# Cross-attention block on one core: start-up schedule rearranged (third chunk's rows earlier, late value projections in the first core stage, first pairs' maxima by transfer, second chunk's scores one step ahead)

## The chip, the cores and the metric

The kernel runs on one core of one Trainium2 chip. The metric is the device time of one execution in microseconds. Three timed executions of the kernel before gave 369.19, 369.12 and 360.27 us (median 369.12). The profiled execution took 359.56 us, and its profile spans 357.7 us.

## The reference

One cross-attention layer with a feed-forward part, float32, batch 4, 1024 query rows, 77 context rows, width 256, 16 heads of 16, hidden width 1024:

```
q  = layernorm(x)   @ Wq.T        kv = layernorm(ctx) @ Wkv.T  -> k, v per head
attn = softmax(q k^T / sqrt(16))  out = attn v
x  = x + out @ Wo.T + bo
h  = silu(x @ W1.T + b1)
x  = x + h @ W2.T + b2
```

## The kernel before

**Tiling.** The 4096 query rows are cut into 8 chunks of 512 (`C`), two for each batch. A chunk is named by a pair: FIRST is (0, 0), SECOND is (0, 1), THIRD is (1, 0). Matrix products that need float32 accuracy are made of three products of a high and a low part (`SPLITS`), so almost every operand exists twice, the high part written by ScalarE and the low part by VectorE.

**Stages of a chunk.** (1) Layer norm: VectorE takes statistics (`stats_of`, `mean_var`), GpSimd the reciprocal root (`norm`), VectorE scales (`normalise`); TensorE transposes (`turn_x`) and projects the queries (`project_q`). SP spreads the queries by transfer into `q_stack`. (2) Maxima: TensorE computes scores with the key matrix laid out block-diagonally (`scores`, or `scores_by_bank` for SECOND, which gives each of two banks to VectorE on its own), VectorE reduces each tile to the negated maximum (`find_max`), TensorE transposes the maxima (`turn_max`), VectorE copies them out (`turned_max`), and SP writes each pair of heads' two rows into rows 3 and 67 of `q_stack` (`send_max`), so that the next product subtracts them. (3) The "core": for each of eight pairs of heads TensorE computes the scores again, keys by queries (`pair_scores`), ScalarE exponentiates (`exps`), and for each two pairs TensorE multiplies with the values (`values`), whose interleaved columns of ones also give the sums. (4) Output projection, residual (`project_o`, `add_o`), transposition (`turn_x2`, `turned_x2`, `x2_lo`). (5) Feed-forward: eight `up_tile`s with silu, and eight `down_tile`s.

**Order.** There is no planner. Each engine's program is written out by hand and runs strictly in order; semaphores join the engines. From THIRD on, two routines `part1` and `part2` repeat per chunk (`phases`, a loop and an unrolled tail): part 1 interleaves the core of a chunk with the down tiles of the chunk before the last, part 2 interleaves up tiles with the queries and maxima of the next chunk. FIRST and SECOND have an order of their own, written out between line 1154 and line 1246 for TensorE, 563 to 637 for ScalarE, 839 to 882 for VectorE, 333 to 366 for SP, and 427 to 475 for GpSimd. The change touches this start-up alone, apart from the count that `pair_scores` waits for.

**What the change touches.** In FIRST and SECOND the maxima of pairs 0 and 1 (`SENT` = 2) are not sent by SP: `first_pairs` adds them by a second product with a column of the identity (line 1093). The values of batches 2 and 3 (`project_v(2)`, `project_v(3)`, line 1060) are projected after SECOND's core, beside the first up tiles, from copies that GpSimd made (`late_wv`, `late_ctx`). FIRST's rows `xs[0]` receive the bias `bo` in place (`add_bo`, line 409), and are read again by `add_o`; so the third chunk's rows are loaded into `xs[0]` (line 365) after FIRST's `add_o` has given both halves of `x2`. The scores of THIRD are issued in halves (one `t` at a time) between up tiles, and six idle transposes (`keep_busy`, line 1245) stand ahead of its `turn_max`. ScalarE fetches the silu table (line 546) ahead of copying the turned x2 (line 514).

Of the kernel before, what the change touches and what calls it, by code (L numbers as in the profile page):

```python
# [24 lines left out]
P = 128  # L25
# [39 lines left out]
def upto(c, n, k=0):  # L65

    i, u = c
    return i * (2 * n) + (n * u + k)


def build(nc, x, ctx_in, wqT, wkvT, woT, w1T, w2T, params, bo_d, b2_d, out):
# [4 lines left out]
    with es:  # L76
# [65 lines left out]
        LAST = ((NC - 1) // 2, (NC - 1) % 2)  # L142
        xn_flat = xn[:, :, :].rearrange("p q d -> p (q d)")
        last_o, last_inv = xn_flat[:, 0:C], xn_flat[:, C:2 * C]

        def packed(c, t):

# [103 lines left out]
        def _(sp):  # L251
# [93 lines left out]
                sp.wait_ge(S["q_lo_ready"], t + 1)  # L345
                stack_queries(sp, 1, 1, t)
            sp.wait_ge(S["mt_ready"], upto(FIRST, 1, 1))
            for g in range(SENT, NP):
                send_max(FIRST, g)

            sp.wait_ge(S["q_hi_ready"], upto(SECOND, KT, KT))
# [6 lines left out]
            for g in range(SENT, NP):  # L358
                send_max(SECOND, g)

            sp.wait_ge(S["w2_lo_ready"], 1)
            gather_o(SECOND, 0)
            gather_o(SECOND, 1)
            sp.wait_ge(S["x2_ready"], upto(FIRST, 2, 2))
            sp.dma_start(xs[0][:], x_d[2]).then_inc(x_loaded[0], 16)
            part2(SECOND, THIRD, FIRST, True)

            phases(sp, part1, part2)
# [5 lines left out]
        def _(pool):  # L374
# [30 lines left out]
            def add_bo(c):  # L405

                pool.wait_ge(S["xn_ready"], upto(c, QT, QT))
                _, u = c
                pool.tensor_tensor(xs[u][:], xs[u][:], bo_row[:].unsqueeze(1).broadcast_to([P, QT, D]),
                                   ALU.add).then_inc(S["xbo_ready"], 1)  # L410

            def lo(dst, raw, hi, ready, done):
# [27 lines left out]
            choose_keys(0)  # L440
            lo(wo[1][:], wo_raw, f32(wo[0][:]), "wo_hi_ready", "wo_lo_ready")
            pool.wait_ge(S["rows_loaded"], 32)
            add_bo(FIRST)
            add_bo(SECOND)
            lo(w2[1][:], w2_raw, f32(w2[0][:]), "w2_hi_ready", "w2_lo_ready")
# [21 lines left out]

            pool.wait_ge(S["s_ps"], upto(SECOND, QT * KT, QT * KT))
            spread_keys(1)
            pool.wait_ge(S["st_ps"], upto(SECOND, NP, NP))  # L470
            choose_keys(1)
            part2(SECOND, THIRD, FIRST, True)
            norm(THIRD)
            pool.wait_ge(S["h_lo_ready"], 2)
            add_bo(THIRD)

            phases(pool, part1, part2)
# [2 lines left out]
        def _(act):  # L480
# [66 lines left out]

            def projected_v(b):
                act.wait_ge(S["vd_ps"], b + 1)
                act.activation(v_all[:, b, :], (PROJ[b - 2] if b >= 2 else AB_BANKS[b])[0:NK, 0:D], ACT.Copy).then_inc(S["v_ready"], 1)  # L550

            def exps(core, g):
                act.wait_ge(S["st_ps"], upto(core, NP, g + 1))
# [26 lines left out]
            for g in range(NP):  # L580
                if g == PTR - 1:
                    act.wait_ge(S["wo_lo_ready"], 1)
                exps(FIRST, g)
            act.wait_ge(S["o_raw_ready"], upto(FIRST, QT, 2))
            for j in (2, 3):
                act.wait_ge(S["pv_ps"], upto(FIRST, QT, j + 1))
                act.activation(o_raw[:, j, :], BANK[AB[j % 2]], ACT.Copy).then_inc(S["o_raw_ready"], 1)
            for g in range(NP):
                exps(SECOND, g)
                if g == 3:  # L590
                    for k in range(KT):
                        act.wait_ge(S["at_ps"], k + 1)
                        act.activation(xt[0][:, k, :], CD_BANKS[k], ACT.Copy).then_inc(S["o_hi_ready"], 1)
            fetch_silu()
            turned_x2(FIRST, CD_BANKS)

            def part1(core, down, nxt, prev):
                if core is None:
# [22 lines left out]
            act.wait_ge(S["w1_lo_ready"], 1)  # L621
            act.wait_ge(S["w2_lo_ready"], 1)
            silu_of(FIRST, 0)
            projected_v(2)
            silu_of(FIRST, 1)
            projected_v(3)
            silu_of(FIRST, 2)
            turned_hi(THIRD, TURNED)
            silu_of(FIRST, 3)
            queries_hi(THIRD, PROJ)  # L630
            act.wait_ge(S["pv_ps"], upto(SECOND, QT, QT))
            act.wait_ge(S["v_ready"], B)
            place_values(1)
            silu_of(FIRST, 4, 5)
            scaled_hi(SECOND, 0)
            silu_of(FIRST, 6, 7)
            scaled_hi(SECOND, 1)
# [25 lines left out]
        def _(dve):  # L663
# [122 lines left out]
            def add_o(c, banks):  # L786

                i, u = c
                if not known(c, FIRST):

                    dve.wait_ge(out_stored[u], i * 16)
                dve.wait_ge(S["xbo_ready"], upto(c, 1, 1))
                for s in range(2):
                    dve.wait_ge(S["op_ps"], upto(c, 2, s + 1))
                    q = slice(2 * s, 2 * s + 2)
                    dve.tensor_tensor(x2[u][:, q, :], banks[s].rearrange("p (q d) -> p q d", q=2),
                                      xs[u][:, q, :], ALU.add).then_inc(S["x2_ready"], 1)

            def o_lo(c, k):

# [54 lines left out]
            o_lo(FIRST, 0)  # L855
            o_lo(FIRST, 1)
            save_o(SECOND, 1)
            add_o(FIRST, CD_BANKS)
            save_o(SECOND, 2)
            x2_lo(FIRST, CD_BANKS)  # L860
            stats_of(THIRD)
            mean_var(THIRD)
            save_o(SECOND, 3)
            invert_sums(SECOND, 0)
            dve.wait_ge(S["at_ps"], KT)
            normalise(THIRD)
            split_h(FIRST, 0)
            for k in range(KT):
                turned_lo(THIRD, TURNED, k)
            invert_sums(SECOND, 1)  # L870
            split_h(FIRST, 1)
            for t in range(KT):
                queries_lo(THIRD, PROJ, t)
            find_max(THIRD, 0)
            scale_o(SECOND, 0)
            find_max(THIRD, 1)
            o_lo(SECOND, 0)
            find_max(THIRD, 2)
            find_max(THIRD, 3)
            turned_max(THIRD, TURNED[0])  # L880
            scale_o(SECOND, 1)
            o_lo(SECOND, 1)

            def part1(core, down, nxt, prev):
                late = prev is not None
# [69 lines left out]
        def _(pe):  # L955
# [107 lines left out]
            def pair_scores(core, g):  # L1063

                if g % QPT == 0:
                    pe.wait_ge(q_stack_loaded[g // QPT], upto(core, Q_DMAS * 16, Q_DMAS * 16))
                if g == 0:
                    if core[1] == 0:
                        pe.wait_ge(S["k_stack_ready"], core[0] + 1)
                if g >= 2:  # L1070
                    pe.wait_ge(S["exp_ready"], upto(core, NP, g - 1))
                pe.wait_ge(max_row_loaded[g], upto(core if g >= SENT else step(core, -2), 16, 16))
                for e in range(2):
                    half = slice(HALF * e, HALF * e + HALF)
# [96 lines left out]
            turn_max(FIRST, BANK["B"])  # L1171
            project_q(SECOND, CD_BANKS, (1,), (1, 2))

            first_pairs(FIRST)
            scores_by_bank(SECOND, 0, 0)
            pair_scores(FIRST, 2)
            scores_by_bank(SECOND, 0, 1)
            pair_scores(FIRST, 3)
            values(FIRST, 0)
            scores_by_bank(SECOND, 1, 0)  # L1180
            pair_scores(FIRST, 4)
            scores_by_bank(SECOND, 1, 1)
            pair_scores(FIRST, 5)
            values(FIRST, 1)
            scores_by_bank(SECOND, 2, 0)
            pair_scores(FIRST, 6)
            scores_by_bank(SECOND, 2, 1)
            pair_scores(FIRST, 7)
            values(FIRST, 2)
            scores_by_bank(SECOND, 3, 0)  # L1190
            scores_by_bank(SECOND, 3, 1)
            values(FIRST, 3)
            turn_max(SECOND, BANK["C"])

            pe.wait_ge(S["exp_ready"], upto(FIRST, NP, NP))
            first_pairs(SECOND)
            pe.wait_ge(S["o_raw_ready"], upto(FIRST, QT, QT))
            turn_o(0)
            turn_o(1)
            pair_scores(SECOND, 2)  # L1200
# [15 lines left out]
            pair_scores(SECOND, 6)  # L1216
            project_o(FIRST, CD_BANKS, (1,))
            pair_scores(SECOND, 7)
            values(SECOND, 2)
            turn_x2(FIRST, CD_BANKS)  # L1220
            values(SECOND, 3)
            pe.wait_ge(S["exp_ready"], upto(SECOND, NP, NP))
            project_v(2, PROJ[0])
            up_tile(FIRST, 0)
            up_tile(FIRST, 1)
            project_v(3, PROJ[1])
            up_tile(FIRST, 2)
            turn_x(THIRD, TURNED, 0)
            turn_x(THIRD, TURNED, 1)
            up_tile(FIRST, 3)  # L1230
            pe.wait_ge(S["v_ready"], B)
            project_q(THIRD, PROJ)
            scores(THIRD, 0, True, (0,))
            up_tile(FIRST, 4)
            scores(THIRD, 0, True, (1,))
            scores(THIRD, 1, True, (0,))
            up_tile(FIRST, 5)
            scores(THIRD, 1, True, (1,))
            scores(THIRD, 2, True, (0,))
            up_tile(FIRST, 6)  # L1240
            scores(THIRD, 2, True, (1,))
            scores(THIRD, 3, True, (0,))
# [125 lines left out]
```

## Time and profile before

| | |
|---|---|
| timed executions | 369.19, 369.12, 360.27 us |
| profiled execution | 359.56 us |
| its span | 357.7 us |
| TensorE busy | 347.9 us, 97% of the span |
| VectorE, ScalarE, GpSimd busy | 240.8, 177.5, 77.1 us |
| chain that ended last | TensorE 85%, VectorE 7%, transfers 3%, ScalarE 2% |
| a repeated phase | 40.2 to 40.4 us between the first down tiles of two chunks |

An engine's busy time is the sum of its instructions' durations; "idle before" in a row names what the engine waited for last. Times at the head of a row are microseconds from the start of the span.

### The profile page before, as it was taken

The page shows a single profiled execution, that of the slowest core. Times are in us where ns is not written, and L with a number is a line of the kernel's source. Part 1 is how long each engine was busy: PE and PEld are TensorE (multiplying, and loading weights), DVE is VectorE, ACT ScalarE, POOL GpSimd, SP SyncE. Part 2 cuts the span into 40 slices and gives each one's busy share as a digit, 9 for nine tenths or more (in the row PEclk, how much of TensorE's full clock was granted, in tenths as well). Part 3 has the DMA queues.
Part 4 walks back from the last instruction along what each step waited for, and adds up shares of the span by engine and source line. Part 5 has one row for each costly group of instructions (what it writes and reads, how often), then busy time and mean ns, then how long its engine had stood idle before and what let it go on. Part 6 is the DMA issues. An engine that isn't in the chain of part 4 may idle for free.

```text
span 357.7 us, 6107 instructions
## 1 busy us (share of the span) xinstructions
PE 347.9 (97%) x2248; PEld 269.1 (75%) x2248; DVE 240.8 (67%) x422; ACT 177.5 (50%) x232; POOL 77.1 (22%) x63
## 2 busy tenths in 40 slices
PE   7989999999999999999999999999999999999997
PEld 7764355678668885788668895788668885789896
DVE  4996666887556893788666893788666881674451
ACT  6568475544565536644565536544545536431320
POOL 7479304110150005400150005400150020002000
PEclk9999999999999999999999999999999999999999
DMA  7861302370225410471225410470225500430101
GB/s 248 325 246 66 114 20 91 52 205 6 73 94 159 101 61 34 112 172 55 74 90 149 109 61 31 110 195 30 67 99 132 129 4 31 113 46 2 59 2 59
DMA packets 24837, 34.23 MB, mean 96 GB/s; under 512 B 5187, under 2 KB 13943, under 8 KB 24559
## 3 DMA queue, kind: packets, MB, share of 16 engines
q1 hardware_dynamic: 23776, 32.56, 31.0%
q10 hardware_dynamic: 1039, 1.37, 1.2%
q8 instruction: 14, 0.23, 0.3%
q14 instruction: 8, 0.07, 0.1%
HBM read 7.93 MB, written 4.19 MB: 34 GB/s over the span
## 4 chain that ended last, share of the span: by engine, by line
PE 85%; DVE 7%; DMA 3%; ACT 2%; issue 1%; POOL 1%; SPq 1%; DVEq 0%; POOLq 0%; ACTq 0%
PE ps L1261 25%; PE ps L1108 21%; PE ps L1122 8%; PE ps L1135 7%; PE ps L1075 5%; PE ps L991 5%; PE ps L984 5%; PE ps L957 5%; DVE neg_max L709 2%; PE ps L1278 2%; DMA o_raw<-in_ctx 1%; DMA h_full<-max_inv 1%; PE ps L1026 1%; DVE xt_lo L696 1%; DVE qt_lo L701 1%
## 5 line engine op out<-in xcount | busy, mean ns | idle before, releaser
L556 ACT ACTIVATE probs<-ps 77x1024 f32<-77x1024 f32 x64 | 62.1, 1017 | 56.1 <-PE ps L1075 54.4
L1261 PE MATMUL ps<-w_hi,h_hi 128*128 128x256 f32 x240 | 71.2, 296 | 0.3 <-issue 0.2
L613 ACT ACTIVATE h_full<-ps,par 128x512 f32<-128x512 f32 x64 | 43.7, 688 | 54.4 <-PE ps L1108 54.3
L1261 PE MATMUL ps<-w_hi,h_lo 128*128 128x256 f32 x240 | 67.5, 281 | 0.0
L1261 PE MATMUL ps<-w_lo,h_hi 128*128 128x256 f32 x240 | 67.4, 281 | 0.0
L1261 PEld LDWEIGHTS ps<-w_hi,h_hi 128*128 128x128 f32 x240 | 45.2, 188 | 18.7 <-issue 16.3
L709 DVE TENSOR_REDUCE neg_max<-ps 128x8 fp32r<-128x616 f32 x56 | 42.5, 793 | 9.4 <-PE ps L991 9.4
L1261 PEld LDWEIGHTS ps<-w_lo,h_hi 128*128 128x128 f32 x240 | 45.2, 188 | 0.0
L1261 PEld LDWEIGHTS ps<-w_hi,h_lo 128*128 128x128 f32 x240 | 45.2, 188 | 0.0
L1108 PE MATMUL ps<-x2t_hi,w_hi 128*128 128x512 f32 x128 | 41.0, 401 | 0.4 <-DVE x2t_lo L808 0.4
L1108 PE MATMUL ps<-x2t_hi,w_lo 128*128 128x512 f32 x128 | 40.1, 394 | 0.0
L1108 PE MATMUL ps<-x2t_lo,w_hi 128*128 128x512 f32 x128 | 40.1, 394 | 0.0
L767 DVE TENSOR_TENSOR h_lo<-h_full,h_hi 128x1024 fp32r<-128x1024 f32 x32 | 39.2, 1226 | 1.1
L765 DVE CAST h_hi<-h_full 128x1024 fp32r<-128x1024 f32 x32 | 22.0, 689 | 19.7 <-ACT h_full L613 19.7
L401 POOL TENSOR_TENSOR var_eps<-mv,eps 128x4 f32<-128x4 f32 x8 | 1.6, 203 | 151.0 <-DVE mv L685 151.0
L1122 PE MATMUL ps<-probs,v_ones 77*32 77x512 f32 x256 | 34.1, 605 | 0.0
L465 POOL TENSOR_TENSOR x<-x,b_row 128x1024 f32<-128x1024 f32 x8 | 19.3, 2417 | 62.4 <-PE ps L957 62.4
L991 PE MATMUL ps<-k_diag,qt_hi 128*128 128x308 f32 x128 | 27.9, 322 | 1.6 <-DVE neg_max L709 0.6
L991 PEld LDWEIGHTS ps<-k_diag,qt_hi 128*128 128x128 f32 x128 | 21.4, 188 | 10.1 <-DVE neg_max L826 3.9
L774 DVE COPY o_raw<-ps 128x512 f32<-128x512 f32 x30 | 20.0, 670 | 13.3 <-PE ps L1122 13.3
L1108 PEld LDWEIGHTS ps<-x2t_hi,w_lo 128*128 128x128 f32 x128 | 24.1, 188 | 5.6
L1108 PEld LDWEIGHTS ps<-x2t_lo,w_hi 128*128 128x128 f32 x128 | 24.1, 188 | 5.6
(114 smaller groups left out, 534.0 us busy)
## 6 DMA issues: line engine op xcount, KB each, us to landing
q_stack<-qt_hi SPq DMA_DIRECT2D x32, 256.0 KB, 2.4
x<-in_x SPq DMA_DIRECT2D x8, 512.0 KB, 3.3
q_stack<-qt_lo SPq DMA_DIRECT2D x16, 256.0 KB, 4.9
out<-x SPq DMA_DIRECT2D x7, 512.0 KB, 2.8
h_full<-o_raw SPq DMA_DIRECT2D x14, 128.0 KB, 2.6
h_full<-max_inv SPq DMA_DIRECT2D x7, 256.0 KB, 4.4
h_lo<-o_raw SPq DMA_DIRECT2D x12, 128.0 KB, 2.6
h_lo<-max_inv SPq DMA_DIRECT2D x6, 256.0 KB, 5.0
```

The costliest lines, as they stand in the source:

```text
L465: pool.tensor_tensor(x2[u][:], x2[u][:], b2_row[:].unsqueeze(1).broadcast_to([P, QT, D]), ALU.add).then_inc(S["x2b_ready"], 1)
L556: act.activation(probs[0:NK, g % PTR, :, :], PAIR[g % 2][0:NK], ACT.Exp, scale=SCALE).then_inc(S["exp_ready"], 1)
L613: act.activation(h_full[:, f, :], BANK[CD[f % 2]], ACT.Silu, bias=par[:, B1 + f:B1 + f + 1]).then_inc(S["h_full_ready"], 1)
L709: dve.tensor_reduce(neg_max[:, q, :].rearrange("p (a h) -> p a h", a=2)[:, :, QPT * t:QPT * t + QPT], PAIR[t][:, :, 0:HPT // 2 * NK].rearr ...
L765: dve.tensor_copy(h[0][:, t, :], h_full[:, t, :]).then_inc(S["h_hi_ready"], 1)
L767: dve.tensor_tensor(h[1][:, t, :], h_full[:, t, :], f32(h[0][:, t, :]), ALU.subtract).then_inc(S["h_lo_ready"], 1)
L774: dve.tensor_copy(o_raw[:, j, :], BANK[AB[j % 2]]).then_inc(S["o_raw_ready"], 1)
L991: return pe.matmul(bank[:, 0:HPT // 2 * NK], qt[0][:, t, q * P:(q + 1) * P], k_diag[:, t, HPT // 2 * a:HPT // 2 * (a + 1), :], start=True, ...
L1108: last = pe.matmul(BANK[CD[f % 2]], w1[w][:, k, f * P:(f + 1) * P], x2t[a][:, k, :], start=(n == 0 and k == 0), stop=(n == 2 and k == KT - 1))
L1122: last = pe.matmul(BANK[AB[j % 2]][32 * n:32 * n + 32, :], v_ones[:, 4 * j + n, :, :].rearrange("k d e -> k (d e)"), probs[0:NK, (2 * j + ...
L1135: last = pe.matmul(banks[s][:, q * D:(q + 1) * D], xt[a][:, k, (2 * s + q) * P:(2 * s + q + 1) * P], wo[w][:, k, :], start=(m == 0), stop= ...
L1261: last = pe.matmul(BANK[CD[s]][:, q * D:(q + 1) * D], h[a][:, f, (2 * s + q) * P:(2 * s + q + 1) * P], w2[w][:, f, :], start=(f == 0 and q ...
```

## The change

TensorE, FIRST's core: `first_pairs(FIRST)` goes; pairs 0 and 1 become ordinary `pair_scores`, whose maxima come by `send_max`. `project_v(2)` goes ahead of them, `project_v(3)` behind `values(FIRST, 3)`, both into bank A. Each `scores_by_bank(SECOND, ...)` stands one step earlier. `turn_x2(FIRST)` moves ahead of `values(SECOND, 2)`. THIRD's rows are turned after the first up tile, its scores are issued whole, and `keep_busy` goes. SP loads THIRD's rows once GpSimd has added the bias to FIRST's, which now goes into `x2[0]`. VectorE takes THIRD's statistics ahead of `add_o(FIRST)`. ScalarE copies the turned x2 ahead of the table.

```diff
+        def with_bo(c):
+            return x2[0] if known(c, FIRST) else xs[c[1]]
...  SP
-            for g in range(SENT, NP):
+            for g in range(NP):
                 send_max(FIRST, g)
...
             for g in range(SENT, NP):
                 send_max(SECOND, g)
+            sp.wait_ge(S["xbo_ready"], 1)
+            sp.dma_start(xs[0][:], x_d[2]).then_inc(x_loaded[0], 16)
             sp.wait_ge(S["w2_lo_ready"], 1)
             gather_o(SECOND, 0)
             gather_o(SECOND, 1)
-            sp.wait_ge(S["x2_ready"], upto(FIRST, 2, 2))
-            sp.dma_start(xs[0][:], x_d[2]).then_inc(x_loaded[0], 16)
...  GpSimd
-                pool.tensor_tensor(xs[u][:], xs[u][:], bo_row[:]...
+                pool.tensor_tensor(with_bo(c)[:], xs[u][:], bo_row[:]...
...
             pool.wait_ge(S["rows_loaded"], 32)
+            pool.wait_ge(S["late_ready"], 1)
+            pool.wait_ge(S["vd_ps"], 2)
             add_bo(FIRST)
...
             spread_keys(1)
+            norm(THIRD)
             pool.wait_ge(S["st_ps"], upto(SECOND, NP, NP))
             choose_keys(1)
             part2(SECOND, THIRD, FIRST, True)
-            norm(THIRD)
-            pool.wait_ge(S["h_lo_ready"], 2)
+            pool.wait_ge(S["h_lo_ready"], 1)
             add_bo(THIRD)
...  ScalarE
+                if g == 0:
+                    projected_v(2)
                 exps(FIRST, g)
...
+            projected_v(3)
             for g in range(NP):
                 exps(SECOND, g)
...
+            turned_x2(FIRST, CD_BANKS)
             fetch_silu()
-            turned_x2(FIRST, CD_BANKS)
...
             silu_of(FIRST, 0)
-            projected_v(2)
-            silu_of(FIRST, 1)
-            projected_v(3)
-            silu_of(FIRST, 2)
             turned_hi(THIRD, TURNED)
-            silu_of(FIRST, 3)
+            silu_of(FIRST, 1, 2)
             queries_hi(THIRD, PROJ)
...
-            silu_of(FIRST, 4, 5)
+            silu_of(FIRST, 3, 4, 5)
...  VectorE
-            add_o(FIRST, CD_BANKS)
-            save_o(SECOND, 2)
-            x2_lo(FIRST, CD_BANKS)
             stats_of(THIRD)
             mean_var(THIRD)
+            add_o(FIRST, CD_BANKS)
+            dve.wait_ge(S["at_ps"], KT)
+            normalise(THIRD)
+            x2_lo(FIRST, CD_BANKS)
+            save_o(SECOND, 2)
             save_o(SECOND, 3)
             invert_sums(SECOND, 0)
-            dve.wait_ge(S["at_ps"], KT)
-            normalise(THIRD)
-            split_h(FIRST, 0)
             for k in range(KT):
                 turned_lo(THIRD, TURNED, k)
+            split_h(FIRST, 0)
             invert_sums(SECOND, 1)
-            split_h(FIRST, 1)
...
             find_max(THIRD, 0)
+            find_max(THIRD, 1)
             scale_o(SECOND, 0)
-            find_max(THIRD, 1)
+            find_max(THIRD, 2)
             o_lo(SECOND, 0)
-            find_max(THIRD, 2)
             find_max(THIRD, 3)
...
             o_lo(SECOND, 1)
+            split_h(FIRST, 1)
...  TensorE
-                pe.wait_ge(max_row_loaded[g], upto(core if g >= SENT else step(core, -2), 16, 16))
+                pe.wait_ge(max_row_loaded[g], upto(core if g >= SENT or known(core, FIRST) else step(core, -1), 16, 16))
...
-            first_pairs(FIRST)
+            project_v(2, BANK["A"])
             scores_by_bank(SECOND, 0, 0)
+            pair_scores(FIRST, 0)
+            pair_scores(FIRST, 1)
+            scores_by_bank(SECOND, 0, 1)
             pair_scores(FIRST, 2)
-            scores_by_bank(SECOND, 0, 1)
+            scores_by_bank(SECOND, 1, 0)
             pair_scores(FIRST, 3)
+            pe.wait_ge(S["v_ready"], 3)
             values(FIRST, 0)
-            scores_by_bank(SECOND, 1, 0)
+            scores_by_bank(SECOND, 1, 1)
...          (and so on, each one step earlier, up to:)
             values(FIRST, 2)
-            scores_by_bank(SECOND, 3, 0)
             scores_by_bank(SECOND, 3, 1)
             values(FIRST, 3)
+            pe.wait_ge(S["o_raw_ready"], upto(FIRST, QT, 3))
+            project_v(3, BANK["A"])
             turn_max(SECOND, BANK["C"])
...
             pair_scores(SECOND, 7)
+            turn_x2(FIRST, CD_BANKS)
             values(SECOND, 2)
-            turn_x2(FIRST, CD_BANKS)
             values(SECOND, 3)
             pe.wait_ge(S["exp_ready"], upto(SECOND, NP, NP))
-            project_v(2, PROJ[0])
             up_tile(FIRST, 0)
-            up_tile(FIRST, 1)
-            project_v(3, PROJ[1])
-            up_tile(FIRST, 2)
             turn_x(THIRD, TURNED, 0)
             turn_x(THIRD, TURNED, 1)
+            up_tile(FIRST, 1)
+            up_tile(FIRST, 2)
+            project_q(THIRD, PROJ)
             up_tile(FIRST, 3)
-            pe.wait_ge(S["v_ready"], B)
-            project_q(THIRD, PROJ)
-            scores(THIRD, 0, True, (0,))
+            scores(THIRD, 0, True)
             up_tile(FIRST, 4)
-            scores(THIRD, 0, True, (1,))
-            scores(THIRD, 1, True, (0,))
+            scores(THIRD, 1, True)
...          (and so on: one whole scores behind each of up tiles 3 to 6)
             up_tile(FIRST, 7)
-            scores(THIRD, 3, True, (1,))
-            keep_busy(BANK["A"], 6)
             turn_max(THIRD, TURNED[0])
```

## Rows read from the trace of the kernel before

**Rows 1.** The page: TensorE's busy time, share of the span, instructions.
```profile
PE 347.9 (97%) x2248; PEld 269.1 (75%) x2248; DVE 240.8 (67%) x422; ACT 177.5 (50%) x232; POOL 77.1 (22%) x63
```
**Rows 2.** Busy by stretch: stretch, its length, PE, PEld, DVE, ACT, POOL, clock, DMA.
```profile
29.11:42.79 13.68, 12.93 (x70) 4.88 (x69) 9.14 (x20) 9.15 (x11) 8.69 (x3) 1.00 0.31 118
42.79:55.60 12.81, 12.62 (x93) 7.57 (x89) 6.86 (x15) 8.43 (x10) 1.54 (x2) 1.00 0.07 24
55.60:60.10 4.50, 4.10 (x30) 1.68 (x28) 2.45 (x5) 3.48 (x5) 3.03 (x2) 1.00 0.44 150
60.10:81.50 21.40, 20.34 (x99) 15.76 (x99) 18.30 (x33) 9.35 (x16) 3.65 (x4) 1.00 0.44 108
105.13:121.78 16.65, 16.61 (x82) 13.64 (x81) 12.14 (x18) 9.01 (x13) 0.00 (x0) 1.00 0.67 177
```
**Rows 3.** Timeline around FIRST's first pairs: start, length, engine, line, work, idle before.
```profile
28.95 2.77 SPq L305 DMA_DIRECT2D q_stack<-max_inv  x5
...
30.02 0.75 DVE L701 SCALAR_TENSOR_TENSOR qt_lo<-ps,q_bias,qt_hi 128x512 fp32r<-128x512 f32 x1 [0.44 <-ACT qt_hi L507]
...
30.52 1.93 ACT L556 ACTIVATE probs<-ps 77x1024 f32<-77x1024 f32 x2 [0.53 <-PE ps L1093]
...
30.83 0.55 PE L991 MATMUL ps<-k_diag,qt_hi 128*128 128x308 f32 x2
...
31.59 0.46 PE L1075 MATMUL ps<-q_stack,k_stack 64*77 64x512 f32 x2 [0.22 <-ACT probs L556]
```
**Rows 4.** Chain that ended last: start, length, engine, tile, line.
```profile
32.99 0.99 PE ps L1122 x8
...
34.90 0.79 PE ps L991 x2
...
63.16 0.86 PE ps L1060 x4
```
**Rows 5.** Waits between 24 and 60 us: for whom, total, times, longest.
```profile
PEld ps L991 <- DVE neg_max L826: 3.9, 9, 0.8
```
**Rows 6.** Timeline of SECOND's maxima: issue, then the first product that needs them.
```profile
43.94 3.17 SPq L305 DMA_DIRECT2D q_stack<-max_inv  x6
...
46.06 0.46 PE L1075 MATMUL ps<-q_stack,k_stack 64*77 64x512 f32 x2
```
**Rows 7.** The repeated-value transfers (line 279): issues, then their landing times.
```profile
L279 SPq DMA_DIRECT2D h_lo<-max_inv x6: 622/625/1493, 73.1 to 276.9; - x6
...
DMA to landing us min/median/max: 4.3/4.4/5.7
```
**Rows 8.** Timeline where SECOND's core ends.
```profile
55.32 0.69 DVE L796 TENSOR_TENSOR x<-ps,x 128x512 f32<-128x512 f32 x1 [1.25 <-PE ps L1135]
...
56.59 1.09 PE L957 MATMUL ps<-ident,x 128*128 128x128 f32 x8
...
56.75 1.28 ACT L546 ACT_TABLE_LOAD   x1
...
58.15 1.07 ACT L514 ACTIVATE x2t_hi<-ps 128x512 fp32r<-128x512 f32 x2
```
**Rows 9.** Timeline of the first up tiles: THIRD's statistics and normalising.
```profile
59.97 1.39 DVE L678 BATCH_NORM_STATS2 stats<-x 128x6 f32<-128x256 f32 x4
60.10 0.74 PE L1108 MATMUL ps<-x2t_hi,w_hi 128*128 128x512 f32 x2 [0.40 <-DVE x2t_lo L808]
...
61.40 0.38 DVE L685 BATCH_NORM_AGGREGATE mv<-stats 128x2 f32<-128x6 f32 x4
...
62.13 1.02 POOL L403 TENSOR_TENSOR rstd<-var_eps,neg_half 128x4 f32<-128x4 f32 x1
...
63.26 1.38 DVE L691 TENSOR_SCALAR xn<-x,mv,rstd 128x256 f32<-128x256 f32 x4 [0.46 <-POOL rstd L403]
```
**Rows 10.** Timeline ahead of THIRD's `turn_max`: the idle transposes.
```profile
80.13 0.82 PE L957 MATMUL ps<-ident 128*128 128x128 f32 x6
```
**Rows 11.** Landing times of the loads of rows in the repeated phases (line 287).
```profile
DMA to landing us min/median/max: 3.2/3.3/3.4
```

More of the change, by code:

```diff
@@ L408, in add_bo @@
                 _, u = c
-                pool.tensor_tensor(xs[u][:], xs[u][:], bo_row[:].unsqueeze(1).broadcast_to([P, QT, D]),
+                pool.tensor_tensor(with_bo(c)[:], xs[u][:], bo_row[:].unsqueeze(1).broadcast_to([P, QT, D]),
                                    ALU.add).then_inc(S["xbo_ready"], 1)
@@ L549, in projected_v @@
                 act.wait_ge(S["vd_ps"], b + 1)
-                act.activation(v_all[:, b, :], (PROJ[b - 2] if b >= 2 else AB_BANKS[b])[0:NK, 0:D], ACT.Copy).then_inc(S["v_ready"], 1)
+                act.activation(v_all[:, b, :], BANK["ABAA"[b]][0:NK, 0:D], ACT.Copy).then_inc(S["v_ready"], 1)
             def exps(core, g):
@@ L796, in add_o @@
                     dve.tensor_tensor(x2[u][:, q, :], banks[s].rearrange("p (q d) -> p q d", q=2),
-                                      xs[u][:, q, :], ALU.add).then_inc(S["x2_ready"], 1)
+                                      with_bo(c)[:, q, :], ALU.add).then_inc(S["x2_ready"], 1)
             def o_lo(c, k):
@@ L1172, in _ @@
             project_q(SECOND, CD_BANKS, (1,), (1, 2))
-            first_pairs(FIRST)
+            project_v(2, BANK["A"])
             scores_by_bank(SECOND, 0, 0)
+            pair_scores(FIRST, 0)
+            pair_scores(FIRST, 1)
+            scores_by_bank(SECOND, 0, 1)
             pair_scores(FIRST, 2)
-            scores_by_bank(SECOND, 0, 1)
+            scores_by_bank(SECOND, 1, 0)
             pair_scores(FIRST, 3)
+            pe.wait_ge(S["v_ready"], 3)
             values(FIRST, 0)
-            scores_by_bank(SECOND, 1, 0)
+            scores_by_bank(SECOND, 1, 1)
             pair_scores(FIRST, 4)
-            scores_by_bank(SECOND, 1, 1)
+            scores_by_bank(SECOND, 2, 0)
             pair_scores(FIRST, 5)
             values(FIRST, 1)
-            scores_by_bank(SECOND, 2, 0)
+            scores_by_bank(SECOND, 2, 1)
             pair_scores(FIRST, 6)
-            scores_by_bank(SECOND, 2, 1)
+            scores_by_bank(SECOND, 3, 0)
             pair_scores(FIRST, 7)
             values(FIRST, 2)
-            scores_by_bank(SECOND, 3, 0)
             scores_by_bank(SECOND, 3, 1)
             values(FIRST, 3)
+            pe.wait_ge(S["o_raw_ready"], upto(FIRST, QT, 3))
+            project_v(3, BANK["A"])
             turn_max(SECOND, BANK["C"])
@@ L1197, in _ @@
             pe.wait_ge(S["o_raw_ready"], upto(FIRST, QT, QT))
+            pe.wait_ge(S["v_ready"], B)
             turn_o(0)
@@ L1218, in _ @@
             pair_scores(SECOND, 7)
+            turn_x2(FIRST, CD_BANKS)
             values(SECOND, 2)
-            turn_x2(FIRST, CD_BANKS)
             values(SECOND, 3)
             pe.wait_ge(S["exp_ready"], upto(SECOND, NP, NP))
-            project_v(2, PROJ[0])
             up_tile(FIRST, 0)
-            up_tile(FIRST, 1)
-            project_v(3, PROJ[1])
-            up_tile(FIRST, 2)
             turn_x(THIRD, TURNED, 0)
             turn_x(THIRD, TURNED, 1)
+            up_tile(FIRST, 1)
+            up_tile(FIRST, 2)
+            project_q(THIRD, PROJ)
             up_tile(FIRST, 3)
-            pe.wait_ge(S["v_ready"], B)
-            project_q(THIRD, PROJ)
-            scores(THIRD, 0, True, (0,))
+            scores(THIRD, 0, True)
             up_tile(FIRST, 4)
-            scores(THIRD, 0, True, (1,))
-            scores(THIRD, 1, True, (0,))
+            scores(THIRD, 1, True)
             up_tile(FIRST, 5)
-            scores(THIRD, 1, True, (1,))
-            scores(THIRD, 2, True, (0,))
+            scores(THIRD, 2, True)
             up_tile(FIRST, 6)
-            scores(THIRD, 2, True, (1,))
-            scores(THIRD, 3, True, (0,))
+            scores(THIRD, 3, True)
             up_tile(FIRST, 7)
-            scores(THIRD, 3, True, (1,))
-            keep_busy(BANK["A"], 6)
             turn_max(THIRD, TURNED[0])
```

## The prediction

> **What bounds the kernel now.** The page first: TensorE is busy 97% of the span, so a change pays only if it takes work off TensorE or closes one of its gaps [rows 1]. The table by stretch shows where gaps are. A repeated stretch of up tiles, queries and scores has 16.61 us of TensorE in 16.65; its granted clock is 1.00, as in every stretch listed. The start-up is looser: 0.75 us idle in FIRST's core (29.11 to 42.79), 0.19 in SECOND's (to 55.60), 0.40 at its end (to 60.10) and 1.06 in the first up stretch (to 81.50) [rows 2]. More is hidden in busy time, since pipelined products look longer when the next weights wait: the weight loads for SECOND's scores waited 3.9 us in 9 places for VectorE's maxima [rows 5], and two such products took 0.79 us in the chain where 0.55 do [rows 3, 4]. All of the change lies before 81.50, the start of THIRD's first down tile, and the phases behind it have no slack; so the question is when that down tile starts.
>
> **FIRST's core, start.** Before, the added product of line 1093 frees ScalarE at 30.52 [rows 3]. After, TensorE is free at 29.18 (29.11, where pairs 0 and 1 began, and pipelining); `project_v(2)` costs 0.86 (its four products in the chain [rows 4]) and ends at 30.04. SECOND's first scores still wait for the low queries, which end near 30.7 [rows 3], and run 0.55 from 30.83, to 31.4. Now pair 0 needs its transferred maxima. They are issued at 28.95 [rows 3]. No landing time is shown for these small transfers. SECOND's, issued at 43.94, had landed when pair 2 began at 46.06, so at most 2.12 us [rows 6]; the lower end is nothing, the upper end the larger transfers of line 279 with up to 5.7 [rows 7]. I take 2.12 or less, the same kind of transfer: landed by 31.1, ahead of the scores' end. Pairs 0 and 1 cost what their first products cost before; exponentials begin at 31.8 instead of 30.52, **1.3 late**. Pair 2 waits for exponential 0 and pair 3 for exponential 1 (two in 1.93 us [rows 3]), so `values(FIRST, 0)` begins at 34.3 instead of 32.99. ScalarE's `projected_v(2)` falls into its idle time, and SP's two added sends (0.55 each, five in 2.77 us) delay the queries of SECOND by nothing, since these wait for pair 3 anyway.
>
> **FIRST's core, rest.** From `values(0)` to `turn_max` TensorE has 4 values of 0.99 [rows 4], 4 pairs of 0.46, 5 scores of 0.55 (six before), together 8.55, and `project_v(3)` of 0.86: 9.4. Each scores tile now has a pair or a values between it and the last, so most of VectorE's delay is covered; two save copies of o (0.6 each) now stand ahead of the maxima that the next tile needs and cost about 0.3 each. 34.3 + 9.4 + 0.6 gives `turn_max` at 44.35, against 42.79: **1.55 late**. Ends: 0.9 late if the copies cost nothing, 4.6 late if the first transfer took 5.7.
>
> **SECOND's core.** Order unchanged, 12.81 us [rows 2]: `values(SECOND, 2)` could start at 57.15. THIRD's rows are now loaded behind SP's sends for SECOND, issue 48.7; loads of rows landed in 3.2 to 3.4 [rows 11], so by 52.1. VectorE reaches the statistics at 53.9 and takes 1.39 and 0.38 for them [rows 9], to 55.5; the first half of `add_o` is 0.6 late, which its second half, waiting for TensorE until 56.85, absorbs. x2 is complete at 57.55. `turn_x2`, now ahead of `values(2)`, waits 0.4 and takes 1.0, the two values 2.0: the first up tile can start at 60.55. Must the low x2 be there? ScalarE turns to the copies at once instead of behind the table load of 1.28 us [rows 8]; the last copy ends at 59.3. VectorE normalises THIRD in 1.38 from 57.55 (GpSimd's root takes 1.02 [rows 9] plus its start, there by 57.1) and finishes the low parts at 60.25. So 60.55 stands, **0.45 later** than 60.10, with 0.3 of slack; the copy of `project_v(2)` that stood in front of the tile is what paid for it.
>
> The table load now runs from 59.3 to 60.6, under the first up tile, whose silu it would meet at 61.95. The Trainium skill ("ScalarE: Activation LUTs", What ACT_TABLE_LOAD costs) gives about 1.28 us for the load and 1.38 more for draining. This trace shows 1.28 and the next activation right behind it; by the page's sum silu would start at 61.95 as well, and the total would move by no more than 0.1.
>
> **Up tiles and THIRD's maxima.** The order becomes that of the repeated phase, whose stretch takes 16.65 us [rows 2]; inside this one stand also the eight transposes of `turn_x`, 1.0 (as x2's eight [rows 8]). I add 0.2 for waits. 60.55 + 17.85 = **78.4** for the first down tile, against 81.50. What went: the second `project_v` (0.86), `keep_busy` (0.8 [rows 10]), and 1.9 of waits for low parts and maxima. Cover is thin in one place: VectorE must turn the low rows (ready 64.6) before `project_q` at 65.8, and the low queries (70.0) before the scores at 70.0. GpSimd's added waits cost nothing: its copies and `project_v(1)` are done before it reaches `add_bo`. `split_h(FIRST, 1)` goes last, as in the repeated phase, and is wanted 9 us later.
>
> **Sum.** 81.5 − 78.4 = 3.1 us earlier, and the repeated phases carry it through: 359.56 − 3.1 = 356.5 for an execution like the profiled one. Of the timed runs the lowest, 360.27, lies 0.7 above the profiled one, while the median, 369.12, lies 9.6 above with nothing in this trace to account for it. I predict 357.0, between 359.56 − 3.1 and 360.27 − 3.1; a median like the one shown would be 366.0.
>
> **Rivals.** (A) *Late softmax eats the gain*: the first exponentials come 1.3 late, and if every later scores tile still waits for VectorE as before, and x2 arrives another 0.6 late, 1.5 to 2 of the 3.1 are lost: 358 to 358.5. For it: the 3.9 us of waits, and ScalarE's eight exponentials at 0.96 being close to TensorE's work. Against: tiles now lie over 1 us apart. Chance 0.22. (B) *The transfer is exposed*: pair 0 waits for row 3 of `q_stack`. From 2.45 us of landing on (28.95 to 31.4) each microsecond costs one; above 5.5 the kernel is slower than before. At 5.7, the longest row, it is 0.15 slower, 359.7, and more if SP's eight sends land one after another. Against: at most 2.12 in the row of the same kind. Chance 0.06. (C) *Nothing moves*: the freed waits reappear at THIRD's maxima, since VectorE was busy 18.3 of 21.4 us there; it does the same work in 17.85 us now, less statistics, normalising and one save copy that moved ahead (some 3.8). 14.5 in 17.85 leaves room. 359 to 360; chance 0.12. (D) *More than forecast*: refills hidden in busy time vanish as well, 354.8 to 355.5, chance 0.1. The forecast, 2.3 to 4 us less, has 0.5.
>
> **How the numbers follow.** The range must take in both levels at which the kernel before was timed: 354.8 to 367.0, the upper end being 369.1 less 2.1. The likeliest case's own range is 355.5 to 358. A difference under about 2%, 7 us, can't be told from no change in this kernel. No case reaches 7 us in like executions; removable idle and work in the whole start-up add up to about 5. So within 2% has 0.86, and I leave 0.1 for faster, mainly since the median shown stands 9.6 above the profile, and 0.04 for slower.
>
> **What would show it.** Right: exponentials of FIRST from about 31.8, pair 0 not waiting for a transfer, the first up tile near 60.5 after `values`, no waits over 0.3 up to `turn_max`, the first down tile near 78.4, later phases at 40.2 to 40.4. Wrong: pair 0 idle until after 31.6 and released by a transfer; statistics waiting for the load; an up tile released by the low x2; `project_q` by the low rows; a granted clock under 1.00 where `keep_busy` was.

## The result, and the profile after

The changed kernel took 356.81 us (median of four, 356.61 to 357.04); the kernel before took 364.69 (median of four: 369.19, 369.12, 360.27, 360.09). The executions of before at 368 to 370 for which a clock is on record all have a mean granted clock of 0.967 instead of 1.00; so every ratio and every time of a run below comes from executions with a clock of 0.99 or more, and like is compared with like. That ratio is **0.9903, 95% interval [0.9884, 0.9923]**: 3.4 us less, no difference by the bound of 2%. The 7.9 us between the two medians are no measure of the change: 364.69 is only the middle between two executions near 369 and two near 360. The profiled execution took 356.61 us, 2.95 less than that of before; its span is 354.8 us.

The page after, TensorE's line (answering [rows 1]):

```profile
PE 344.8 (97%) x2238; PEld 268.3 (76%) x2238; DVE 240.6 (68%) x422; ACT 177.8 (50%) x232; POOL 77.5 (22%) x63
```

Ten matmul records fewer and 3.1 us less busy: four added products and six idle transposes went. The table by stretch of the changed kernel, cut at the same events as [rows 2] (the columns are the same):

```profile
28.95:44.08 15.13, 13.41 (x73) 5.29 (x72) 9.43 (x20) 10.23 (x13) 9.66 (x4) 1.00 0.27 104
44.08:57.09 13.01, 12.81 (x90) 7.62 (x88) 8.45 (x23) 8.22 (x10) 2.04 (x3) 1.00 0.20 68
57.09:60.43 3.34, 2.94 (x27) 1.28 (x25) 3.34 (x8) 3.19 (x4) 2.40 (x2) 1.00 0.00 0
60.43:78.26 17.83, 17.79 (x92) 14.54 (x89) 13.66 (x20) 8.73 (x16) 3.25 (x2) 1.00 0.55 138
101.93:118.58 16.65, 16.61 (x81) 13.64 (x81) 12.13 (x18) 9.02 (x13) 0.00 (x0) 1.00 0.67 177
```

FIRST's core is 1.45 us longer than before, with more idle in it (1.72 against 0.75 us). SECOND's is 0.20 longer: its `turn_max`, now behind `project_v(3)`, took 0.59 us where it took 0.41 before. Its end is 1.2 shorter. The up stretch is 3.6 shorter and has 0.04 us of idle where there was 1.06; the repeated stretch is the same to the hundredth. The timeline of TensorE at the events that the prediction named:

```profile
28.95 1.03 PE L1066 MATMUL ps<-x 128*77 128x256 f32 x4
30.76 0.55 PE L997 MATMUL ps<-k_diag,qt_hi 128*128 128x308 f32 x2 [0.78 <-DVE qt_lo L707]
31.24 0.69 PE L1081 MATMUL ps<-q_stack,k_stack 64*77 64x512 f32 x4
...
34.12 1.06 PE L1128 MATMUL ps<-probs,v_ones 77*32 77x512 f32 x8
...
36.38 0.80 PE L997 MATMUL ps<-k_diag,qt_hi 128*128 128x308 f32 x2 [0.33 <-DVE neg_max L832]
...
44.08 0.59 PE L1032 MATMUL ps<-ident,neg_max 128*16 128x128 f32 x4
...
57.55 1.09 PE L963 MATMUL ps<-ident,x 128*128 128x128 f32 x8 [0.40 <-DVE x L802]
...
60.43 0.73 PE L1114 MATMUL ps<-x2t_hi,w_hi 128*128 128x512 f32 x2
...
77.95 0.41 PE L1032 MATMUL ps<-ident,neg_max 128*16 128x128 f32 x4
78.26 0.38 PE L1265 MATMUL ps<-w_hi,h_hi 128*128 128x256 f32 x1
```

Pairs 0 and 1 (31.24) run right behind the scores: no transfer is waited for. The one new large gap, 0.78 us, waits for SECOND's low queries, as foreseen between 30.04 and 30.83. The copies of o cost the gap at 36.38 (and one like it at 39.77), each 0.33 us, just over the 0.3 that the prediction gave as the most it would see there. From 60.43 to 77.95 no gap of TensorE stands in the timeline.

VectorE and ScalarE of the changed kernel, at the end of SECOND's core (compare [rows 8, 9]):

```profile
53.73 1.40 DVE L684 BATCH_NORM_STATS2 stats<-x 128x6 f32<-128x256 f32 x4
...
57.41 1.62 DVE L697 TENSOR_SCALAR xn<-x,mv,rstd 128x256 f32<-128x256 f32 x4
58.96 1.28 DVE L814 TENSOR_TENSOR x2t_lo<-ps,x2t_hi 128x512 fp32r<-128x512 f32 x2
```

```profile
58.24 1.08 ACT L521 ACTIVATE x2t_hi<-ps 128x512 fp32r<-128x512 f32 x2
59.34 1.28 ACT L553 ACT_TABLE_LOAD   x1
```

THIRD's rows are measured at 53.73, normalised by 59.0, and the low x2 is ready at 60.2, 0.2 ahead of TensorE.

### The profile page after: what moved, and what is told of

Read it like the earlier page. It is cut to its first block, busy times and chain, and to the rows that moved or that the text cites. A ratio compares the mean times of both kernels' runs of the same rounds, so it can differ in the third digit from the quotient of the medians.

```text
span 354.8 us, 6090 instructions
## 1 busy us (share of the span) xinstructions
PE 344.8 (97%) x2238; PEld 268.3 (76%) x2238; DVE 240.6 (68%) x422; ACT 177.8 (50%) x232; POOL 77.5 (22%) x63
## 4 chain that ended last, share of the span: by engine, by line
PE 86%; DVE 6%; DMA 5%; ACT 1%; issue 1%; POOL 1%; SPq 0%; DVEq 0%; ACTq 0%; POOLq 0%
PE ps L1265 26%; PE ps L1114 22%; PE ps L1128 9%; PE ps L1141 7%; PE ps L990 5%; PE ps L1081 5%; PE ps L997 5%; PE ps L963 5%; DMA x<-in_x 3%; PE ps L1282 2%; DMA h_full<-max_inv 1%; DVE neg_max L715 1%; PE ps L1032 1%; DVE o_raw L780 1%; DVE xt_lo L702 1%
## 5 line engine op out<-in xcount | busy, mean ns | idle before, releaser
L997 PE MATMUL ps<-k_diag,qt_hi 128*128 128x308 f32 x128 | 26.9, 319 | 2.1 <-DVE qt_lo L707 0.8
```

The lines of the kernel that those rows point to most:

```text
L997: return pe.matmul(bank[:, 0:HPT // 2 * NK], qt[0][:, t, q * P:(q + 1) * P], k_diag[:, t, HPT // 2 * a:HPT // 2 * (a + 1), :], start=True, ...
```

## The experiments

The runs were timed in three groups, with the kernel before timed in each: runs 1 to 4 (before has a mean of 359.92 us at full clock), runs 5 to 8 (360.28) and runs 9 to 12 (359.70). The ratio of a run is against before of its own group. The changed kernel is "C"; it was timed with the result and in the second group. Times of a run are medians. One thing about the timelines: the same instruction does not start at the same time in every profile even where nothing ahead of it was changed. FIRST's `turn_max` starts between 27.47 and 28.38 us in the profiles of these kernels (27.74 in C's), so gains are read from differences inside one profile.

**1. First core changed, tail as before.** C with everything behind SECOND's last pair in the old order.

```diff
-            turn_x2(FIRST, CD_BANKS); values(SECOND, 2)
+            values(SECOND, 2); turn_x2(FIRST, CD_BANKS)
...          (THIRD's load, statistics, table, up tiles and split scores as before)
+            keep_busy(BANK["A"], 6)
```

> First core as changed (pairs by transfer, both late value projections in it, second scores advanced), everything behind SECOND's last pair in the old order (rows of THIRD loaded late, silu table ahead of the x2 copies, split scores, idle transposes). Theory 'the gain is in the tail': turn_max of SECOND 1.3 us late (44.1), first up tile about 61.4 since it waits for the low x2 as before, the first down tile 0 to 0.5 us later than the 81.5 of before; time equal to before within 0.3%, about 360.3. Rival 'the advanced scores bring half the gain': first down tile near 80, 358.5.

Measured 361.06 us, ratio 1.0031 [1.0017, 1.0044]: 1.1 us **slower** than before. Its chain that ended last:

```profile
57.99 1.28 ACT L552
60.00 1.29 DVE x2t_lo L814 x2
61.29 1.32 DVE stats L684 x4
...
69.00 1.68 PE ps L990 x6
...
82.53 3.01 PE ps L1270 x24
```

and the first up tile in its timeline:

```profile
61.39 0.70 PE L1114 MATMUL ps<-x2t_hi,w_hi 128*128 128x512 f32 x2 [1.47 <-issue]
```

The first up tile waits until 61.39, where 61.4 was forecast. The timeline names no releaser for this wait; the chain shows the low x2 being written from 60.00 to 61.29, right up to it. The next step missed: with `project_v(3)` gone from the up tiles the first down tile was to come at 81.5 to 82.0, and came at 82.5. The up stretch took 21.06 us against 21.40, 0.34 less and not 0.86: THIRD's statistics, normalising and low rows are pieces of the chain, so most of the removed product's time came back as waiting. The rival that the advanced scores bring half the gain is out.

**2. First core as before, tail changed.**

```diff
-            project_v(2, BANK["A"])
+            first_pairs(FIRST)
...          (scores, pairs and values of FIRST's core as before)
+            project_v(2, PROJ[0])
             up_tile(FIRST, 0)
...
             up_tile(FIRST, 1)
+            project_v(3, PROJ[1])
```

> First core as before (added product, scores not advanced, value projections of batches 2 and 3 beside the up tiles), tail as changed. Theory: turn_max of SECOND at 42.8, first up tile 60.1 behind project_v(2), the tail 17.9 plus 0.86 for project_v(3), first down tile 78.8; about 357.2, some 0.5 us above the changed kernel. Rival 'the first core brings half': 358.5.

Measured 356.81 us on the four executions of eight at full clock, ratio 0.9913 [0.9893, 0.9933]. C itself, timed again (run 8), has 356.88 and 0.9902. At full clock **the gain is in the tail**; the change of FIRST's core adds nothing that these runs resolve, and the interval of about 0.7 us to either side leaves room for the 0.5 us that was forecast. In its profile the up stretch took 18.82 us (68.48 to 87.30), 0.99 more than C's 17.83: with the rows early, `project_v(3)` costs its full time there, while C pays for it in FIRST's core instead. The other four executions took 365.3 us with a mean clock of 0.967, and this kernel's profile is one of them; run 5 takes that up.

**3. The idle transposes back.**

```diff
+            keep_busy(BANK["A"], 6)
             turn_max(THIRD, TURNED[0])
```

> The changed kernel with the six idle transposes back ahead of THIRD's turn_max. Theory 'they are plain work on TensorE now': first down tile 0.4 to 0.7 us later, about 357.4. Rival 'they guard the clock': granted clock under 1.00 somewhere in the changed kernel and not here, time at or under 356.8.

Measured 357.37 us, ratio 0.9924 [0.9909, 0.9939], 0.5 us above C as forecast, though C was timed in another group and the intervals overlap. The granted clock is 0.999 or 1.00 in all six executions, as in all nine of C without the transposes: nothing here shows them guarding the clock, and the time fits plain work.

**4. Maxima ahead of the copies of o.**

```diff
-            save_o(FIRST, 0)
             find_max_by_bank(SECOND, 1, 1)
+            save_o(FIRST, 0)
             find_max_by_bank(SECOND, 2, 0)
-            save_o(FIRST, 1)
             find_max_by_bank(SECOND, 2, 1)
+            save_o(FIRST, 1)
```

> The changed kernel, but VectorE takes the maxima of tiles (1,1) and (2,1) of SECOND ahead of the copies of o 0 and 1. Theory 'the copies delay the next scores': the two gaps of 0.33 us and two stretched products (0.8 where 0.55 do) go, SECOND's turn_max 1.0 to 1.2 us earlier (43.0), time about 355.7. Rival 'ScalarE's exponentials take over': its idle gaps there are 0.5 to 0.85, so the gain is under 0.5 us, 356.4.

Measured 356.3 us, ratio 0.9904 [0.9883, 0.9926]. Both gaps of 0.33 us are gone from its timeline:

```profile
35.89 0.79 PE L997 MATMUL ps<-k_diag,qt_hi 128*128 128x308 f32 x2
...
38.98 0.79 PE L997 MATMUL ps<-k_diag,qt_hi 128*128 128x308 f32 x2
...
43.30 0.59 PE L1032 MATMUL ps<-ident,neg_max 128*16 128x128 f32 x4
```

but the two tiles are still stretched to 0.79. `turn_max` is at 43.30, with the scores' start 0.20 earlier than in C: 0.58 us gained, not 1.0 to 1.2. That equals the prediction's own 0.3 for each copy; the expectation of this run, which also claimed the stretching, was too high. The timed executions alone don't show the gain, since the ratio is C's own. Their 356.3 is also near the rival's 356.4, but the rival's mechanism is not what limits: ScalarE still has 0.20 us or more idle ahead of each exponential behind the first four (the smallest of these gaps was 0.49 in C).

**5. Maxima of the first pairs by product, in the gap.**

```diff
-            for g in range(NP):
+            for g in range(SENT, NP):
                 send_max(FIRST, g)
...          (pair_scores waits for the sent rows of pairs 2 to 7 only)
             project_v(2, BANK["A"])
+            first_pairs(FIRST)
             scores_by_bank(SECOND, 0, 0)
-            pair_scores(FIRST, 0)
-            pair_scores(FIRST, 1)
```

> The changed kernel, but FIRST's pairs 0 and 1 take their maxima by the added product (as before the change) instead of by transfer, in the 0.78 us in which TensorE waited for the low queries; everything else as changed. Theory 'the transfer gives nothing, its removal of 1.2 us of products is paid by later exponentials': exponentials from about 31.1 instead of 31.75, values(FIRST, 0) at 33.5 to 33.8, 0.3 to 0.6 us less than the changed kernel, 356.3. Rival 'less work on TensorE wins': 0.4 to 1.2 us more, 357.5.

Only one execution of six kept full clock, at 356.86, so neither theory on its time is settled; exponentials begin at 31.61, with everything 0.35 later in this profile than in C, so 0.5 earlier than C's. What it did show is the clock: in the other five (362.9 to 363.5 us) its mean was 0.976. The table by stretch, TensorE alone being of interest, the granted clock in the third column from the right:

```profile
32.00:34.60 2.60, 2.17 (x9) 1.15 (x8) 1.83 (x5) 1.98 (x3) 2.60 (x2) 1.00 0.01 5
35.20:50.00 14.80, 14.80 (x54) 4.59 (x53) 5.68 (x13) 6.21 (x7) 4.51 (x3) 0.50 0.28 108
52.00:60.00 8.00, 7.85 (x56) 3.88 (x52) 4.96 (x12) 5.80 (x8) 0.00 (x0) 1.00 0.22 70
```

From 34.7 to 51.8 us TensorE had 1.2 GHz, half its speed, while being busy all the time. The kernel of run 2, which has before's first core, shows the same from 32.7 on:

```profile
30.60:32.70 2.10, 1.88 (x9) 0.96 (x9) 1.36 (x4) 2.10 (x3) 2.10 (x2) 1.00 0.02 8
32.70:55.90 23.20, 22.89 (x84) 9.50 (x82) 9.36 (x22) 9.57 (x11) 6.58 (x3) 0.50 0.25 92
```

It lasts until 56.6, 23.8 us. Half speed for 23.8 of 363.6 us makes a mean of 0.967, the mean that the executions of before at 368 to 369.5 have too; and its cost (365.3 against 356.8, 8.5 us) is near the 8 to 9.5 us that those lie above 360. So the 9 us between the timed executions of before are most likely this same stretch at half speed. That is worked out from the means: no execution of before at 369 was profiled.

How often it happens depends on FIRST's core. A mean clock under 0.99 stands in 15 of the 43 executions of before whose clock is on record and in 4 of 8 of run 2, which has the same first core: 19 of 51. With C's first core it stands in 5 of 58: none of 9 of C, 9 of run 1, 6 of run 3 and 5 of run 11; 2 of 6 in run 4, and 1 each of 5, 6 and 12 in runs 7, 9 and 10. Runs 1 and 2 were timed in one group: 0 of 9 and 4 of 8. So the new first core, which gains nothing at full clock, makes the expensive executions rarer. By these counts that is worth some 2.6 us on average (19 of 51 at 8.5 us, less 5 of 58 at about 6.2), which is an estimate. It is not a matter of less idle time ahead of the fall: between 29 and 33 us TensorE is busy for 2.94 us in C and 3.78 in before. What settles whether a given execution falls is not shown.

**6. Pairs 0 and 1 ahead of the scores.**

```diff
+            pair_scores(FIRST, 0)
+            pair_scores(FIRST, 1)
             scores_by_bank(SECOND, 0, 0)
-            pair_scores(FIRST, 0)
-            pair_scores(FIRST, 1)
```

> The changed kernel, but pairs 0 and 1 of FIRST stand right behind project_v(2), ahead of SECOND's first scores, so that pair 0 shows when its transfer lands. Theory: landing at most 2.12 us after the issue, pair 0 between 29.8 and 31.0, exponentials from 30.3 to 31.4, scores up to 0.9 later; time within 0.5 us of the changed kernel. Rival 'the transfer takes 2.4 us or more': pair 0 at 31.3 or later, and the kernel at least 0.5 us slower, 357.4.

Measured 356.84 us, ratio 0.9905 [0.9875, 0.9934]. Now the pair waits for its transfer, and shows when it lands; SP issued the first at 28.68:

```profile
28.68 4.31 SPq L309 DMA_DIRECT2D q_stack<-max_inv  x8
```

```profile
30.48 0.97 PE L1081 MATMUL ps<-q_stack,k_stack 64*77 64x512 f32 x4 [0.69 <-DMA q_stack<-max_inv]
```

1.80 us from issue to the first product, the measured value of the prediction's "2.12 or less". In C this ends 0.56 us before the pair's turn, so it is hidden. The rival of an exposed transfer falls. Only two of the six executions kept full clock. In the profile, at a mean of 0.963, the clock fell at 33.2 us and stayed down to 60.5, 27.3 us; the transfer lies before that.

**7. `project_v(3)` behind `turn_max`.**

```diff
-            project_v(3, BANK["A"])
             turn_max(SECOND, BANK["C"])
+            project_v(3, BANK["A"])
```

> The changed kernel with project_v(3) behind SECOND's turn_max instead of ahead of it, so that it runs while VectorE copies the turned maxima. Theory: the four first products of SECOND's pairs already fill most of that copy, so only their last wait of 0.15 and the head start are won: 0.2 to 0.4 us less, 356.5. Rival: nothing, 356.8.

Measured 356.29 us, ratio 0.9888 [0.9869, 0.9908], 0.6 us below C in the same group (run 8, 0.9902 [0.9884, 0.9921]); the intervals overlap, so the times alone don't show the gain. The profiles of runs 4 and 11, which differ by this edit, do: from SECOND's first scores to the first up tile run 4 takes 29.09 us and run 11 28.81, so the edit gives 0.28, inside the 0.2 to 0.4 of the theory.

This run's profile is the one of five executions whose clock fell. Up to the fall its order and its gaps are C's, whose clock stayed at 1.00:

```profile
30.50 0.55 PE L997 MATMUL ps<-k_diag,qt_hi 128*128 128x308 f32 x2 [0.78 <-DVE qt_lo L707]
...
32.55 0.46 PE L1081 MATMUL ps<-q_stack,k_stack 64*77 64x512 f32 x2 [0.28 <-ACT probs L563]
```

```profile
33.00:34.00 1.00, 1.00 (x6) 0.50 0.02 8
...
48.00:50.00 2.00, 2.00 (x11) 0.50 0.04 8
50.00:52.00 2.00, 2.00 (x10) 0.99 0.01 4
```

So these gaps don't decide by themselves whether the clock falls.

**8. The changed kernel again.**

> The changed kernel itself, beside the others on this chip: 356.8 within 0.3, ratio 0.990. If the time differs from 356.8 by more than 0.5, the differences of the others are read against this run.

Measured 356.88 us, ratio 0.9902 [0.9884, 0.9921].

**9. THIRD's rows late.** C with SP's load behind x2, VectorE's statistics behind the low x2, and GpSimd's `norm(THIRD)` behind its `part2`, as before.

```diff
-            sp.wait_ge(S["xbo_ready"], 1)
+            sp.wait_ge(S["x2_ready"], upto(FIRST, 2, 2))
             sp.dma_start(xs[0][:], x_d[2]).then_inc(x_loaded[0], 16)
...
-            stats_of(THIRD); mean_var(THIRD)
             add_o(FIRST, CD_BANKS)
-            normalise(THIRD)
             x2_lo(FIRST, CD_BANKS)
             save_o(SECOND, 2)
+            stats_of(THIRD); mean_var(THIRD)
             save_o(SECOND, 3)
             invert_sums(SECOND, 0)
+            normalise(THIRD)
```

> The changed kernel with THIRD's rows loaded, measured and normalised as late as before (load behind add_o of FIRST, statistics behind the low x2), TensorE's order as changed. Theory 'the early rows carry the tail': statistics near 61, normalised rows near 65.6, turn_x waits 3.5 to 4 us behind the first up tile, time about 360. Rival 'only the waits ahead of the up tile mattered': within 1 us of the changed kernel.

Measured 362.95 us, ratio 1.0094 [1.0073, 1.0116]: 6.1 us above C, and slower than before. The timeline:

```profile
61.57 1.41 DVE L683 BATCH_NORM_STATS2 stats<-x 128x6 f32<-128x256 f32 x4 [0.18 <-DMA x<-in_x]
...
64.88 1.38 DVE L696 TENSOR_SCALAR xn<-x,mv,rstd 128x256 f32<-128x256 f32 x4 [0.46 <-POOL rstd L407]
```

```profile
66.31 1.97 PE L962 MATMUL ps<-ident,xn 128*128 128x128 f32 x8 [3.59 <-DVE xn L696]
```

The wait is the 3.5 to 4 us expected. On top, the eight transposes behind it took 1.97 us instead of C's 1.04; the clock fell:

```profile
66.20:69.50 3.30, 3.19 (x12) 2.90 (x13) 1.30 (x3) 1.19 (x2) 0.00 (x0) 0.52 0.45 86
```

TensorE stood idle for 3.59 us and then had half speed for about 3 us, some 1.6 us more (3.3 us at a mean clock of 0.52). Together 5.2; the stretch from the first up tile (61.06) to the first down tile (84.19) is 5.3 us longer than C's. Another 0.64 is in this profile already at FIRST's `turn_max` (28.38 against 27.74), ahead of anything that the edit touches. The timed loss is 6.1, so 0.8 of it has no cause shown. The early rows carry the tail; TensorE's new order without them loses.

**10. The silu table first.**

```diff
-            turned_x2(FIRST, CD_BANKS)
             fetch_silu()
+            turned_x2(FIRST, CD_BANKS)
```

> The changed kernel with the silu table fetched ahead of ScalarE's copies of the turned x2, as before. Theory: copies 1.4 us later, low x2 at 61.6, first up tile 1.0 to 1.2 us later, 357.9. Rival 'hidden': no change, 356.9. If draining cost 1.38 more than the trace shows, 2.4 us later.

Median 357.79 us, 0.9 above C; ratio 0.9966 [0.9942, 0.999], widened by three executions of eleven near 360. ScalarE's timeline:

```profile
58.05 1.28 ACT L553 ACT_TABLE_LOAD   x1
59.34 0.20 ACT L553 ACTIVATE rsum<-par 128x1 f32<-128x1 f32 x1
59.45 1.06 ACT L521 ACTIVATE x2t_hi<-ps 128x512 fp32r<-128x512 f32 x2
```

```profile
61.46 0.71 PE L1114 MATMUL ps<-x2t_hi,w_hi 128*128 128x512 f32 x2 [1.14 <-issue]
```

The first up tile is 1.03 late (1.21 if the times are set to the same start of `turn_x2`), as the trace's 1.28 for the load had it. ScalarE's last exponential ended at 58.03, the load ran from 58.05 to 59.33, and the next activation began at 59.34: the 1.38 us of draining which the Trainium skill ("ScalarE: Activation LUTs", What ACT_TABLE_LOAD costs) adds to each load do not appear in this trace.

**11 and 12. Both small edits together (runs 4 and 7), and the same with idle transposes in the thin stretch.**

```diff
+            keep_busy(BANK["A"], 4)
             turn_max(FIRST, BANK["B"])
...
             project_v(2, BANK["A"])
+            pe.wait_ge(S["mt_ready"], 1)
+            keep_busy(BANK["B"], 6)
...
             scores_by_bank(SECOND, 0, 1)
+            keep_busy(BANK["B"], 2)
```

> The changed kernel with two edits of the earlier runs together: maxima of tiles (1,1) and (2,1) ahead of the copies of o, and project_v(3) behind turn_max of SECOND. Theory: the gains add, 0.5 and 0.5 us, 355.8. Rival: the first only shifts the wait to turn_max, 356.3.

> As the run with both edits, and with idle transposes in three gaps of TensorE between 27 and 33 us: four ahead of FIRST's turn_max, six ahead of SECOND's first scores, two behind its second. Theory 'the granted clock falls in FIRST's core after this thin stretch': time as with both edits, within 0.3, and no execution with a clock under 0.99. Rival 'thinness has nothing to do with it': executions with a clock of 0.963 to 0.976 at 362 or more remain.

Both edits: 355.94 us, ratio 0.9891 [0.9871, 0.9912], the lowest median of all, some 0.9 below C; their intervals against before overlap, so the times leave it likely that it beats C. The profile agrees: from SECOND's first scores to the first up tile C takes 29.67 us and this kernel 28.81, 0.86 less, and the stretch behind it is as long as C's. With fillers: 356.25, ratio 0.9900 [0.9881, 0.9918]. All five executions of either kept a clock of 0.99 or more, so whether the fillers do anything stays open.

## Why the prediction was right or wrong

**The step that failed** is the last one of the sum: setting the forecast against the times shown. The working gave 3.1 us less for like executions, 0.9%, and 3.4 came. But the number put down, 357.0, stood against a median of 369.12, which reads as 12 us or 3.3%; no such change was worked out, and like executions show none. Of the 9.6 us between that median and the profile the prediction said that nothing in the trace accounts for them, kept 366.0 as a second reading, and stretched the range to 367.0. The missing term is the granted clock in FIRST's core: 23.8 us at half speed, 8.5 us (measured in run 2; for before's own executions at 369 it rests on the same first core and the same mean clock of 0.967). The prediction had the clock only as a sign at `keep_busy`; the place was some 47 us earlier, and the number of executions that it hits changes with FIRST's core (run 5). Two of three times lying 2.5% above the third called for a rival with the clock as its mechanism, and for the change to be put down as a share of like executions.

**FIRST's core, start**: exponentials at 31.75 (forecast 31.8), `values(0)` at 34.12 (34.3). The transfer took 1.80 us where 2.12 was taken as bound, and was hidden.

**FIRST's core, rest**: `turn_max` at 44.08 (44.35), 1.29 late instead of 1.55. The two copies cost 0.3 each (run 4). The end of 4.6 us late for a transfer of 5.7 is added up wrongly: 1.55 and the 3.25 by which it would pass 31.4 make 4.8, and rival B's 0.15 us slower rests on that 3.25. It changes nothing here, as the transfer took 1.80.

**SECOND's core and its end**: the core took 13.01 us where 12.81 was taken over, with `turn_max` 0.18 longer behind `project_v(3)`; x2 complete at 57.49 (57.55), low x2 at 60.2 (60.25), first up tile at 60.43 (60.55). The covering work named there is real: uncovered, the rows cost 6.1 us (run 9), the table 0.9 (run 10).

**Up tiles**: 17.83 us (17.85), low rows at 64.7 (64.6), first down tile at 78.26 (78.4), so 3.24 before 81.50 where 3.1 was forecast. The listing of what went can't be read item by item: `project_v(3)` is counted there as 0.86, but with THIRD's rows late the stretch gets only 0.34 shorter without it (run 1), and with the rows early it gets 0.99 shorter (run 2 against C). The idle transposes are counted as 0.8; putting them back costs 0.5 (run 3).

**The rivals**: late softmax (A) took nothing, since all of FIRST's lateness was already in the sum; exposure (B) and reappearing waits (C) did not occur. The parts were not priced alone in the prediction, and that hid that FIRST's core brings nothing at full clock: runs 1 and 2 say +1.1 us with the old tail and nothing resolved with the new. What it does bring, fewer executions at half clock, the prediction did not look for.

## What to carry to other kernels

When the timed runs fall in two groups over 2% apart, forecast the change within one group and ask first which stage differs between them; a number set against the mixed median forecasts something that was never worked out. Price each part of a bundle alone and in company: here one part lost 1.1 us by itself. Work that only leaves a stretch bound by another engine's chain gains little; bring that chain forward first, and then the same removal pays (0.34 us with the rows late, 0.99 with the rows early). And count how often the granted clock falls before and after: a change can give nothing at full clock and still make such executions rarer.

## What the runs showed of the hardware

TensorE's granted clock can fall to 1.2 GHz and stay there while the engine is busy without a break. In run 5's profile it fell at 34.7 us, behind gaps of 0.51 us (ahead of FIRST's `turn_max`) and 0.43 us (in SECOND's first scores) with TensorE busy between them. It stayed down for 17.1 us there, 17.0 in run 7, 23.8 in run 2 and 27.3 in run 6, and these profiled executions took 6.7, 6.1, 8.7 and 10.5 us more than the same kernels at full clock. The kernel of run 7 and C have the same gaps up to the place, and only the first one's profile shows the fall. The share of executions that fall went from 19 of 51 to 5 of 58 with FIRST's core. A single idle stretch of 3.59 us was followed by about 3 us at half speed (run 9). A transfer of two rows of 2 KB took 1.80 us from issue to use. A table load took 1.28 us, with the next activation 0.01 us behind it.
